# A loop's closing branch marked with a prefetch hint on five engines

## The chip, the cores and the metric

The kernel runs on one core of a Trainium2 chip. Its engines are TensorE (PE, whose weight loads the profile lists as PEld), VectorE (DVE), ScalarE (ACT), GpSimd (POOL) and SyncE (SP). Each has a sequencer of its own that takes its instructions in order, and semaphores bind the engines to each other. The metric is device time in microseconds (us) of one execution.

## The reference

The model embeds 32 images and 32 texts, normalizes, applies a dynamic convolution with softmax weights over nine taps, normalizes again, and sends each of the 10,656 tokens to two of eight experts with a capacity. The expert stage, around whose loop the change is made, computes this:

```python
logits = xf @ Wg
scores, idx = jax.lax.top_k(logits, TOP_K)
weights = jax.nn.softmax(scores, axis=-1)
...
    xg = xpad[buf]
    h = jnp.einsum('ecd,edh->ech', xg, W1)
    act = h[..., :H] * jax.nn.silu(h[..., H:])
    ye = jnp.einsum('ech,ehd->ecd', act, W2)
    wk = jnp.where(keep, weights[:, k], 0.0)
    w_buf = jnp.concatenate([wk, wpad_zero])[buf]
    out = out.at[buf.reshape(-1)].add((w_buf[..., None] * ye).reshape(E * capacity, D), mode='drop')
```

D is 192, H is 512 and there are 8 experts; products are made in fp16 halves, high and low, with sums in fp32.

## The kernel before

Two stages follow one another. The first takes the images and texts through the patches, the convolution and the routing, and writes each token into its slot in a buffer of the device's memory, expert_inputs. The second, the expert stage, works on that buffer in 92 tiles of 256 slots (two chunks of 128).

For each tile SP reads the tile's first row from a table, loads the slots transposed into xeT (four buffers) and their row numbers and weights into slot_meta. PE (`up`, lines 1526 to 1530) makes for each of four slices of the hidden width a gate product in bankG and an up product in bankU, five matmuls each. ACT applies silu to bankG, DVE multiplies with bankU, ACT and DVE split the product into a high and a low half, and PE (`down`, lines 1543 to 1545) multiplies with the second weights into bankY, one tile behind `up`. DVE scales by the slot's weight (line 1465) and POOL adds the rows into the output with an indirect DMA (line 1421). All experts' weights stay in SBUF in one tensor, expert_weights; which expert a tile belongs to is read at run time from the table tile_experts.

Every engine runs the same frame, `loop` (line 1352 on): the body of eight tiles is written out once for tiles 0 to 7, then comes a loop in hardware, `Fori` (line 1355), of NHALF = 9 passes over the same body, then one more body and a last one of four tiles, written out again. In the loop the fourth tile of a pass has one chunk in place of two. The loop is each engine's own: its counter is a register, its end an add and a compare-and-branch on that engine, and no engine waits for another at the turn except by the semaphores of the data. A body on PE begins with two loads of tile_experts (lines 1552 and 1555, for this pass's experts and for the last tile of the pass before), from which the weights' addresses of the first tile are worked out.

In the trace the add is ALU_OP, the closing branch COMPARE_BRANCH and the first register instruction of a pass FUSED_REGOPS, all of line 1355. Rows whose engine ends in q are of the engine's sequencer.

Of the kernel before, what the change touches and what calls it, by code (L numbers as in the profile page):

```python
# [29 lines left out]
NHALF = UNITS % 2 + E  # L30
# [31 lines left out]
def build(nc, x, txt, wpatch, tokb, dw, pw, pwb, akA, akB, akb, ptA, ptB, ptb, wg, wgpair, W1, W2,  # L62
# [19 lines left out]
    with top:  # L82
# [1237 lines left out]
        with st:  # L1320
# [31 lines left out]
            def loop(eng, body):  # L1352

                body(0, BODY)
                with eng.Fori(1, NHALF + 1) as i:
                    body(i, BODY)
                for i in range(NHALF + 1, LASTB):
                    body(i, BODY)
                return body(LASTB, NT - BODY * LASTB)
# [20 lines left out]
            @block.sync  # L1380
            def _(sp):
                def body(i, tiles):
                    for t in range(tiles):
                        n, b = BODY * i + t, t % NX
                        row = sp.value_load(one(tile_row, i, t), min_val=0, max_val=NS)
                        if isinstance(i, int) and i == 0 and t == 0:
                            sp.wait_ge(last_sent, 16 * TOPK * R)
                        wait(sp, up_ready, NJ * (n - NX + 1))
                        settled(sp)
                        nch = chunks(i, t)  # L1390
                        tile = xslots[bass.ds(row, nch * CHUNK), :]
                        sp.dma_start(xT[b][:, 0:3 * nch * CHUNK].rearrange("p (q s) -> p q s", q=3),
                                     tile[:, 0:META].bitcast(fp16), transpose=True).then_inc(xT_loaded[b], 16)
                        wait(sp, meta_done, n - NX + 1)
                        sp.dma_start(slot_meta[b][:, 0:nch, :], tile[:, META:XW].rearrange("(j p) f -> p j f", p=CHUNK))\
                          .then_inc(meta_loaded[b], 16)
                        if first_body(i) and t < 2:
                            load_w(sp, E - 2 + t, raw_of(E - 2 + t), w_loaded[2 + t])
                loop(sp, body)

            @block.gpsimd
            def _(pool):
                for n in range(R, TOPK * R):
                    scatter_rows(NG - 1, n, last_sent)
                nc.gpsimd.iota(unread[:, :], [[1, 1]], base=N, channel_multiplier=1).then_inc(unread_set, 1)
                pool.wait_ge(unread_set, 1)
                for v in range(NY):
                    pool.dma_start(begun[v:v + 1, :], tile_first[0:1, 0:BODY]).then_inc(added[v], 16)

                def body(i, tiles):  # L1410
                    for t in range(tiles):
                        n, v = BODY * i + t, t % NY
                        first = pool.value_load(one(tile_first, i, t), min_val=0, max_val=NT)
                        pool.wait_ge(y_evac, n + 1)
                        for v2 in range(NY):
                            pool.wait_ge(added[v2], 16 + ADD * ((first + NY - 1 - v2) // NY))
                        settled(pool)
                        for c in range(NCH):
                            real = c < chunks(i, t)
                            to = meta[t % NMETA][:, c, 0:1] if real else unread[:, 0:1]  # L1420
                            nc.gpsimd.indirect_dma_start(  # L1421
                                out=out[:, :], out_offset=bass.IndirectOffsetOnAxis(ap=to, axis=0),
                                in_=yb[v][:, c, :] if real else yb[v][0:SPARE, 0, :], in_offset=None,
                                compute_op=ALU.add).then_inc(added[v], 16)
                loop(pool, body)
                for v in range(NY):
                    pool.wait_ge(added[v], adds(v, 0, NT))

            @block.scalar
            def _(act):  # L1430
                def body(i, tiles):
                    for t in range(tiles):
                        n, v, s = BODY * i + t, t % 2, chunks(i, t) * CHUNK
                        if first_body(i) and t in SPLIT_AT:
                            e = SPLIT_AT[t]
                            if e >= E - 2:
                                act.wait_ge(w_loaded[e - E + 4], 64)
                            split_high(act, e, raw_of(e))

                        def high(j):  # L1440
                            act.wait_ge(prod_done, NJ * n + j + 1)
                            if j == 0:
                                wait(act, y_ready, n - 1)
                            nc.scalar.copy(hh[v][:, j, 0:s], hf[j % 2][:, 0:s]).then_inc(hi_done, 1)  # L1444
                        for j in range(NJ):
                            act.wait_ge(gate_ready, NJ * n + j + 1)
                            wait(act, prod_done, NJ * n + j - 1)
                            nc.scalar.activation(sg[j % 2][:, 0:s], bankG[j % 2][:, 0:s], ACT.Silu,  # L1448
                                                 scale=1 / WSCALE).then_inc(silu_done, 1)
                            if j:  # L1450
                                high(j - 1)
                        high(NJ - 1)
                loop(act, body)
# [195 lines left out]
```

## Time and profile before

| what | value |
|---|---|
| median of 3 timed runs | 1398.11 us (1396.71 to 1400.33) |
| span of the profiled execution | 1437.1 us |
| PE busy | 1152.1 us, 80% |
| DVE, ACT, POOL busy | 990.7, 571.0, 672.5 us |
| expert stage, PE's first to the span's end | from 831.2 us |
| nine passes of the loop, on PE | from 883.3 to 1341.4 us |

The profiled execution is one of its own, apart from the timed ones; the page gives its span and no other time of it. A busy PE counts matmuls whose ends are modelled. The loop's stretch is 458 of 1437 us. The rows below are of that stretch but for the first group; a window is a stretch in microseconds from the span's start.

### The profile page before, as it was taken

Reading aid. Unit: us, or ns where it says so; the run is one execution under the profiler, and the core shown is the slowest. Engines: PE = TensorE matmul, PEld = TensorE weight load, DVE = VectorE, ACT = ScalarE, POOL = GpSimd, SP = SyncE. Lnnn points to the kernel's source line nnn. Section 1 sums busy time; section 2 is a strip of 40 time slices with the busy share of each in tenths; the row PEclk is TensorE's granted clock in tenths of the full one; section 3 lists DMA queues with packets and bytes.
Section 4 is the critical chain, followed back from the end, with each engine's and each line's share of the span. In section 5 each row is a group of like instructions: output and inputs, shape, how many; then the busy total and the mean of one; then the engine's idle time right before and its main releaser. Section 6 shows DMA issues by size and latency. Waiting matters only on the chain. (4 is left out here: it accounts for less than half of the span.)

```text
span 1437.1 us, 32220 instructions
## 1 busy us (share of the span) xinstructions
PE 1152.1 (80%) x9280; PEld 959.0 (67%) x9281; DVE 990.7 (69%) x2207; ACT 571.0 (40%) x1685; POOL 672.5 (47%) x534
## 2 busy tenths in 40 slices
PE   5898796886779698675363089999999999999995
PEld 4676575665557576554233068888888888888995
DVE  5117938996979969699997367666666666666663
ACT  2433354544425354252124045444444444444442
POOL 1000220663655546375677626455545455454554
PEclk9899797997979889785685589999999999999998
DMA  9069994655626555454912174544444444444442
GB/s 312 7 171 323 329 320 136 177 162 130 187 91 187 132 153 133 108 141 123 308 45 65 54 138 57 64 63 51 61 64 53 61 63 56 59 59 58 65 63 29
DMA packets 210933, 174.42 MB, mean 121 GB/s; under 512 B 118233, under 2 KB 194439, under 8 KB 210849
## 3 DMA queue, kind: packets, MB, share of 16 engines
q1 hardware_dynamic: 166592, 114.66, 32.6%
q0 software_dynamic: 34000, 33.80, 14.4%
q10 hardware_dynamic: 10256, 24.88, 4.7%
q8 instruction: 47, 0.77, 0.2%
q14 instruction: 38, 0.30, 0.1%
HBM read 69.39 MB, written 87.89 MB: 109 GB/s over the span
## 5 line engine op out<-in xcount | busy, mean ns | idle before, releaser
L1421 POOL DMA_INDIRECT out<-yb,meta x175 | 287.6, 1644 | 302.0 <-DMA out<-yb,meta 173.7
L139 POOL DMA_INDIRECT expert_inputs<-slot_rows,slots x176 | 223.1, 1268 | 68.5 <-issue 59.1
L1448 ACT ACTIVATE silu<-bankG 128x256 f32<-128x256 f32 (+1 forms) x368 | 137.1, 373 | 295.6 <-PE bankG L1530 292.6
L1490 DVE TENSOR_TENSOR hidden<-silu,bankU 128x256 f32<-128x256 f32 (+1 forms) x368 | 150.0, 408 | 132.6 <-PE bankU L1530 84.0
L1183 PE MATMUL bankK<-normedT,conv_w 128*128 128x333 f16 x1296 | 229.9, 337 | 10.9 <-DVE normedT L752 5.6
L1183 PEld LDWEIGHTS bankK<-normedT,conv_w 128*128 128x128 f16 x1296 | 139.1, 110 | 82.5 <-DVE normedT L752 6.6
L810 DVE TENSOR_TENSOR hidden_group<-hidden_group,prod 128x960 f32<-128x960 f32 (+1 forms) x135 | 175.4, 1299 | 0.5
L792 DVE TENSOR_TENSOR prod<-window_values,kb 128x960 f32<-128x960 f32 (+1 forms) x135 | 173.4, 1291 | 3.4
L1543 PE MATMUL bankY<-expert_weights,hidden_high 128*128 x700 | 172.4, 246 | 0.9
L1544 PE MATMUL bankY<-expert_weights,hidden_high 128*128 x700 | 172.7, 247 | 0.0
L1545 PE MATMUL bankY<-expert_weights,hidden_low 128*128 x700 | 172.2, 246 | 0.0
L1444 ACT CAST hidden_high<-hidden 128x256 f16<-128x256 f32 (+1 forms) x368 | 142.9, 388 | 52.0 <-DVE hidden L1490 50.0
L1484 DVE TENSOR_TENSOR hidden_low<-hidden,hidden_high 128x256 f16<-128x256 f32 (+1 forms) x368 | 150.3, 408 | 13.4 <-ACT hidden_high L1444 1.5
L1526 PE MATMUL bankG<-xeT,expert_weights 128*128 128x256 f16 (+1 forms) x368 | 99.1, 269 | 59.4 <-DMA xeT<-expert_inputs 50.2
L421 POOL TENSOR_TENSOR tmp<-variance,pool_constants 128x6 f32<-128x6 f32 x16 | 8.4, 524 | 279.7 <-ACT normed L535 279.7
L1157 PE MATMUL bankH<-wp_sb,patches 128*128 128x192 f32 x768 | 129.6, 330 | 10.4 <-DMA tokb_sb<-in_tokb 10.4
L1157 PEld LDWEIGHTS bankH<-wp_sb,patches 128*128 128x128 f32 x768 | 127.4, 193 | 10.1 <-DMA tokb_sb<-in_tokb 10.1
L1465 DVE TENSOR_SCALAR yb<-bankY,slot_weight 128x192 f32<-128x192 f32 x175 | 65.3, 413 | 65.8 <-PE bankY L1545 65.8
L1526 PE MATMUL bankU<-xeT,expert_weights 128*128 128x256 f16 (+1 forms) x368 | 99.1, 269 | 0.1
L1529 PE MATMUL bankG<-xeT,expert_weights 128*128 128x256 f16 (+1 forms) x368 | 98.8, 269 | 0.0
L1528 PE MATMUL bankG<-xeT,expert_weights 128*128 128x256 f16 (+1 forms) x368 | 98.8, 268 | 0.0
L1530 PE MATMUL bankG<-xeT,expert_weights 128*128 128x256 f16 (+1 forms) x368 | 98.7, 268 | 0.0
(202 smaller groups left out, 2445.2 us busy)
## 6 DMA issues: line engine op xcount, KB each, us to landing
patches<-in_x SPq DMA_DIRECT2D x16, 1536.0 KB, 9.0
expert_inputs<-slot_rows ACTq DMA_DIRECT2D x6, 3430.0 KB, 20.1
token_rows<-rowbuf SPq DMA_DIRECT2D x32, 492.0 KB
window_values<-token_rows SPq DMA_DIRECT2D x32, 264.0 KB
hidden_group<-token_rows SPq DMA_DIRECT2D x32, 264.0 KB
window_values<-token_rows SPq DMA_DIRECT2D x32, 192.0 KB
kb<-token_rows SPq DMA_DIRECT2D x32, 148.5 KB
token_rows<-rowbuf SPq DMA_DIRECT2D x32, 148.0 KB
```

The source lines that it names most:

```text
L139: nc.gpsimd.indirect_dma_start(out=xslots[:, :], out_offset=bass.IndirectOffsetOnAxis(ap=idx[g % 2][:, k, r:r + 1], axis=0), in_=xrow[g % ...
L792: return V.tensor_tensor(to[:, 0:(hi - lo) * D].rearrange("p (a d) -> p a d", d=IPG), vx[g % 2][:, (lo + k) * D:(hi + k) * D].rearrange("p ...
L810: added[k] = done(V.tensor_tensor(acc, acc, prod[k % 2][:, 0:(hi - lo) * D], ALU.add))
L1157: mm = T_.matmul(bankH[c][:, m * D:(m + 1) * D], xb[u][:, m, kc * TI + c * 128:kc * TI + c * 128 + 128], wp_sb[:, kc, :], start=(kc == 0), ...
L1183: mm = T_.matmul(bankK[(u + t) % 2][:, 0:L], conv_w[:, t // 2, part_, k, :], qT[u][:, half, t, k:k + L], start=(n == 0), stop=(n == 3 * K ...
L1421: nc.gpsimd.indirect_dma_start(out=out[:, :], out_offset=bass.IndirectOffsetOnAxis(ap=to, axis=0), in_=yb[v][:, c, :] if real else yb[v][0 ...
L1484: V.tensor_tensor(hl[v][:, j, 0:s], hf[j % 2][:, 0:s], hh[v][:, j, 0:s], ALU.subtract)\
L1490: V.tensor_tensor(hf[j % 2][:, 0:s], sg[j % 2][:, 0:s], bankU[j][:, 0:s], ALU.mult)\
L1526: T_.matmul(o, w(0, lo), high, start=True, stop=False)
L1543: T_.matmul(o, hh[v][:, j, cs], w(0, j), start=(j == 0), stop=False)
L1544: T_.matmul(o, hh[v][:, j, cs], w(1, j), start=False, stop=False)
L1545: mm = T_.matmul(o, hl[v][:, j, cs], w(0, j), start=False, stop=(j == NJ - 1))
```

## The change

The loop is opened by the program's builder in place of the engine's handle, for the one engine that runs it, and with the option that marks the closing branch:

```diff
@@ -1352,7 +1352,7 @@
             def loop(eng, body):
 
                 body(0, BODY)
-                with eng.Fori(1, NHALF + 1) as i:
+                with nc.Fori(1, NHALF + 1, engines=bass.OrderedEngineSet([eng.engine]), hint_back_edge=True) as i:
                     body(i, BODY)
                 for i in range(NHALF + 1, LASTB):
                     body(i, BODY)
```

On PE, at the entry of the loop (the last `down` matmul of the written-out body, then the loop's first instructions):

```order
 L1545 MATMUL bankY<-expert_weights,hidden_low 128x192
 L1355 UNCONDITIONAL_BRANCH
+L1355 BRANCH_PREFETCH_HINT
 L1355 ISA
 L1552 TENSOR_LOAD tile_experts
```

The hint stands ahead of the register instruction and of the load of tile_experts; nothing else on PE has moved.

On DVE, at the same place (the scaling of a tile's result, then the loop's head):

```order
 L1465 TENSOR_SCALAR yb<-bankY,slot_weight 128x192 x2
 L1355 UNCONDITIONAL_BRANCH
+L1355 BRANCH_PREFETCH_HINT
 L1355 ISA
 L75 ISA
```

Here too the hint is one instruction more at the head. ACT, POOL and SP have it at the same place of their loops.

## Rows read from the trace of the kernel before

**Rows 1.** The page: span, and section 1: busy us (share) xinstructions.
```profile
span 1437.1 us, 32220 instructions
...
PE 1152.1 (80%) x9280; PEld 959.0 (67%) x9281; DVE 990.7 (69%) x2207; ACT 571.0 (40%) x1685; POOL 672.5 (47%) x534
```

**Rows 2.** Windows cut at PE's passes; columns as in the first line.
```profile
core 0: us, PE busy (x) PEld busy (x) DVE busy (x) ACT busy (x) POOL busy (x), PEclk, DMA share, GB/s
883.30:934.55 51.25, 50.62 (x504) 43.52 (x502) 31.61 (x105) 21.82 (x64) 24.49 (x16) 1.00 0.47 59
934.55:985.63 51.08, 49.99 (x503) 43.54 (x501) 31.65 (x105) 21.82 (x64) 26.59 (x17) 1.00 0.47 61
...
1290.66:1341.39 50.73, 49.91 (x503) 43.64 (x501) 31.66 (x105) 21.83 (x64) 26.51 (x18) 1.00 0.47 61
```

**Rows 3.** Waits of PE, 934 to 1342 us: in total, times, longest.
```profile
PE bankG L1526 <- issue: 6.4, 8, 1.0
```

**Rows 4.** Timeline of PE, second back-edge: start us, us, instruction, idle before.
```profile
986.92 0.25 PE L1545 MATMUL bankY<-expert_weights,hidden_low 128*128 x1
988.03 0.28 PE L1526 MATMUL bankG<-xeT,expert_weights 128*128 128x256 f16 x1 [0.87 <-issue]
```

**Rows 5.** Line 1355, 985 to 987 us: duration ns min/median/max, first and last start.
```profile
L1355 PEldq ALU_OP  x1: 32/32/32, 985.5 to 985.5; - x1
L1355 PEldq COMPARE_BRANCH  x1: 214/214/214, 985.6 to 985.6; - x1
...
L1355 PEldq FUSED_REGOPS  x1: 50/50/50, 985.9 to 985.9; - x1
```

**Rows 6.** Lines 1552 and 1555, 930 to 1335 us: the same columns.
```profile
L1552 PEldq TENSOR_LOAD <-tile_experts x8: 299/305/562, 935.0 to 1291.0; - x8
...
L1555 PEldq FUSED_REGOPS  x16: 46/98/151, 935.9 to 1292.2; - x16
L1555 PEldq TENSOR_LOAD <-tile_experts x8: 295/350/456, 936.0 to 1291.8; - x8
```

**Rows 7.** Waits of all engines, 934 to 1342 us.
```profile
ACT silu L1448 <- PE bankG L1530: 203.2, 244, 2.9
POOL out L1421 <- DMA out<-yb,meta: 122.9, 46, 3.7
DVE hidden L1490 <- PE bankU L1530: 62.7, 169, 1.1
...
DVE yb L1465 <- PE bankY L1545: 48.2, 56, 1.5
```

**Rows 8.** Line 1355, whole span: duration ns min/median/max, first and last start.
```profile
L1355 PEldq FUSED_REGOPS  x9: 50/50/50, 883.4 to 1290.9; - x9
...
L1355 SPq COMPARE_BRANCH  x9: 40/45/58, 911.1 to 1318.3; - x9
```

**Rows 9.** Line 1355 on PE, 930 to 1335 us: the eight branches taken.
```profile
L1355 PEldq ALU_OP  x8: 32/32/32, 934.4 to 1290.6; - x8
L1355 PEldq COMPARE_BRANCH  x8: 207/210/241, 934.5 to 1290.7; - x8
```

**Rows 10.** Line 1355 on PE, 1336 to 1353 us: the branch not taken.
```profile
L1355 PEldq COMPARE_BRANCH  x1: 76/76/76, 1341.4 to 1341.4; - x1
```

**Rows 11.** DMA queues, 840 to 930 us: packets, MB, share of 16 engines.
```profile
q8 instruction: 10, 0.16, 0.7%
q14 instruction: 6, 0.05, 0.2%
```

**Rows 12.** DMA queues, 940 to 1340 us, all that moved anything.
```profile
q0 software_dynamic: 17248, 11.71, 26.6%
q1 hardware_dynamic: 63952, 11.95, 18.6%
q8 instruction: 1, 0.02, 0.0%
```

**Rows 13.** DMA queues, 1341 to 1360 us.
```profile
q8 instruction: 1, 0.02, 0.4%
```

## The prediction

> **What bounds the kernel now.** I read the busy shares first, then the expert stage alone, since the change touches nothing ahead of it. The profiled execution has a span of 1437.1 us with PE busy 80% of it [rows 1]. The timed runs have a median of 1398.11 us, 39.0 us (2.7%) less; nothing shows which stage gave the difference, so I work out changes in microseconds and add them to the median as they are. The timed runs lie between 1396.71 and 1400.33, so 0.3% (4.2 us) is about what a measurement of this kernel can tell from no change.
>
> Next the windows, cut at PE's own passes through the loop. The second of the nine passes takes 51.08 us and the ninth 50.73, of which PE is busy 49.99 and 49.91, at a granted clock of 1.00 (2.4 GHz) [rows 2]. Through eight passes, 934 to 1342 us, the only idle time of PE that the waits list is 6.4 us in 8 pieces, each ahead of the first bankG matmul of a pass, each put down to "issue", none over 1.0 us [rows 3]. So PE sets the pace of the loop, and the one place where its sequencer is late is the top of a pass.
>
> The timeline of PE around the second back-edge shows it [rows 4]. The last bankY matmul starts at 986.92, lasts 0.25 us, and the first bankG matmul follows at 988.03, 0.87 us idle. The sequencer itself had left the old pass well before that: it branched at 985.6 and did the new pass's first register operation at 985.9 [rows 5], while matmuls of the old pass were still queued. What then fills the time is the body's own head: two loads of tile_experts (median 305 and 350 ns, up to 562) and some register operations of 46 to 151 ns [rows 6], all of which must be done before the weights' address is known. Each 0.1 us added to this head is 0.1 us for PE, and each taken from it is gained.
>
> On the other engines the same line has a cover. In the loop ACT waits 203.2 us for PE's bankG, DVE 62.7 us for bankU and 48.2 us for bankY, POOL 122.9 us for its own adds to land [rows 7]. SP runs ahead: its first back-edge is at 911.1 and PE's at 934.5 [rows 8], and no wait of PE for xeT is among the loop's waits [rows 3].
>
> **The change part by part.** It adds one instruction per engine at the first place of the loop body, and it says of the closing branch that it will be taken. Nothing else moves. So there are four terms.
>
> (1) The instruction itself. The trace has none of its kind. Its neighbours on PE's sequencer at the loop's line are the add (32 ns) and the register operation (50 ns) [rows 9], and the add starts 0.1 us ahead of the branch (985.5 and 985.6 [rows 5]). From above it is bounded by the longest thing at this place, a table load of 562 ns [rows 6]; from below by nothing, 0. I take 0.1 us, as it is nearest to the register operations. Nine passes (the rows list nine register operations of the loop's head on PE, 883.4 to 1290.9 [rows 8]) make 9 x 0.1 = 0.9 us, range 0 to 9 x 0.56 = 5.1 us, all on PE's path, because nothing covers the head of a pass. On DVE, ACT, POOL and SP the same 0.9 us lies under the waits of [rows 7]; without that cover it would be 0.9 us more, once, since they run side by side.
>
> (2) The taken branch. On PE eight of them have a median of 210 ns (207 to 241) [rows 9] and the ninth, which leaves the loop, 76 ns [rows 10]. If a hint made a taken branch as short as one not taken, it would save 8 x 134 ns = 1.07 us. That is the upper end for the branch itself, and 0 the lower one. I take 0, as what the hint would bring near has to be away first, and it is not, as the next term shows.
>
> (3) Instruction blocks. The queues of kind "instruction" tell when code is brought in. Where code is gone through for the first time, 840 to 930 us, with PE at the same kind of work as in the loop's later passes, q8 brings 10 blocks of 16 KB and q14 brings 6 packets [rows 11], so q8 brings one block per 9 us. A pass of 50.9 us that had to be brought in anew would need five or six, eight passes over forty. In the 400 us from 940 to 1340 q8 brings exactly one, and q14 none at all [rows 12]. So the loop's code stays on the engines from its first pass on, and there is no fetch at a back-edge that the hint could bring forward. I count 0.
>
> Here a rule of the Trainium skill speaks the other way: "Runtime: NRT & Kernel Launch", section "Instruction fetch mechanics", says that instructions stream through a small store without reuse and that a taken branch to a target outside of the two pages at hand stalls on a fetch. The trace doesn't agree for this loop: one block in 400 us, and a taken branch 134 ns longer than one not taken. By the rule the sum would come out at the fast rival below, by the rows it stays as it is.
>
> (4) The way out. The hint says "taken" in the ninth pass too, where it is wrong. If the engine then lacks the block behind the loop, PE stalls once. One block costs about 0.4% of 16 engines over 19 us, 1.2 us of packet time [rows 13]. So 0 to 1.2 us or somewhat more, once; I take 0, the lower end: it would be less than one part in a thousand either way, and q8's one packet inside the loop, which no pass before or after it needed, may well be the block behind the loop.
>
> Sum: 0.9 + 0 + 0 + 0 = 0.9 us. On the profiled execution that is 1437.1 to 1438.0, on the median 1398.11 to 1399.0 us. With all ends: from 1398.1 - 1.1 = 1397.0 to 1398.1 + 5.1 + 1.2 = 1404.4.
>
> **The rivals.**
>
> Faster: the heads of the passes are idle for want of code after all. For it: the idle time at the top is put down to "issue", where the profile shows nothing that PE waits for. Against it: the two table loads account for most of it, and no code is brought in. Its price cannot be more than all idle time there, 6.4 us in eight passes [rows 3]: 1398.1 - 6.4 = 1391.7 us. By the skill's rule named above, one block per back-edge at 1.0 us of packet time (0.7% of 16 engines over 90 us for ten blocks [rows 11]), eight times, an estimate of 8 us, gives much the same, 1390. I give this 0.05.
>
> Slower: the hint makes the engine bring in the loop's first block in every pass, though it is there, and something that the pass needs is put out for it or must wait for it. The place is PE's head of a pass, where the sequencer has no lead left. The price is one block each time, 1.0 to 1.2 us [rows 11, 13], in nine passes 9 to 11 us: 1407 to 1409 us. It decides from 0.5 us per pass on (4.2 us over nine). For it: a hint has to do something, and the trace cannot say whether the prefetcher looks first. Against it: such a fetch is a matter of one packet early in a 50.9 us pass, and from 883.30 to 934.55 us, where blocks keep arriving, PE is busy 50.62 of 51.25 us [rows 2]. I give this 0.11.
>
> Slower in another way: the hint waits until PE's queued matmuls are done. The sequencer's lead at that point is 1.27 us: its first register operation of the pass is at 985.9, the last queued matmul ends at 986.92 + 0.25 = 987.17 [rows 4, 5]. That lead would be lost in each of nine passes, 11 us, 1409 us. The sequencer's other register operations do not wait so. 0.04.
>
> No effect: the hint is dropped or ignored on the chip. Then the time is 1398.1 plus the slot of an instruction, within the forecast's own range and not to be told from it by the time.
>
> **How the numbers follow.** The forecast (with no effect, and with one stall at the exit at 1400.2) has 0.80, its own range 1396 to 1403. The fast rival has 0.05, the two slow ones 0.15. A fifth of the chance may fall outside of the range, and runs scatter by some 2 us to each side, so I take 1395 to 1407. Within 0.3% means 1393.9 to 1402.3. Of the forecast's 0.80, about 0.02 lies above (a hint as slow as a table load) and 0.01 below by scatter. That gives faster 0.06, same 0.77, slower 0.17.
>
> **What would show it.** In the profile of the changed kernel each engine should have nine hint instructions of about 0.05 us. The passes of PE should take 50.7 to 51.2 us, PE's waits on "issue" should come to 6.4 to 7.5 us in eight passes, the taken branch should stay near 210 ns, and the instruction queues should stay near empty from 940 to 1340. A q8 count of eight or more there, or five or six per pass, would show that the hint starts fetches; if PE's idle time at the head then grows to 2 us, the slow rival holds. Idle time near 0 at the head would show the fast one. A stall of PE soon after its exit from the loop would show the wrong guess of the ninth pass. The forecast is wrong if the pass's period moves by more than 0.5 us.

## The result and the profile after

The changed kernel takes 1403.58 us (1402.60 to 1405.91, six runs) against 1398.11 us; the ratio is 1.0040, with a 95% interval of 1.0029 to 1.0051. That is 5.5 us slower: inside the range of 1395 to 1407 us that was given, but past the 0.3% within which the forecast put the time.

The profile of before has a span of 1437.1 us, much of whose surplus lies ahead of the expert stage (its first expert matmul is at 831 us, against 788 us here). For comparisons I therefore use a second execution of the kernel before, taken with the experiments and called the control: its span is 1394.9 us, its first expert matmul is at 789 us, and its median 1398.13 us.

The windows of the changed kernel, as in [rows 2]: its third pass and its ninth on PE, then passes two to nine as one, then from PE's exit of the loop to the end of the span.

```profile
943.05:994.23 51.18, 50.15 (x503) 43.51 (x501) 31.68 (x105) 21.80 (x64) 25.52 (x17) 1.00 0.44 59
1250.33:1301.54 51.21, 50.19 (x503) 43.44 (x501) 31.65 (x105) 21.80 (x64) 26.31 (x17) 1.00 0.45 60
891.87:1301.54 409.67, 401.48 (x4003) 347.80 (x4001) 253.81 (x826) 174.41 (x512) 204.20 (x129) 1.00 0.44 59
1301.54:1400.81 99.27, 80.94 (x811) 72.78 (x808) 51.73 (x163) 34.14 (x97) 45.70 (x29) 0.94 0.40 49
```

The same for the control, without the single passes:

```profile
892.50:1299.17 406.67, 399.61 (x4003) 348.82 (x4001) 253.15 (x826) 174.56 (x512) 206.87 (x130) 1.00 0.46 59
1299.17:1394.92 95.75, 80.38 (x811) 73.42 (x808) 51.94 (x163) 34.25 (x97) 45.72 (x29) 0.93 0.42 51
```

The eight passes take 409.67 us, 3.00 us more than the control's 406.67, and the code behind the loop 99.27 us, 3.52 more. A pass is 51.2 us where it was 50.8. The two spans differ by 5.9 us; PE's first pass (51.60 against 51.36 us) and the body ahead of the loop (52.28 against 52.07) give 0.24 and 0.21 more, and what lies ahead of the stage gives 1.1 us back, which no edit explains. In the eight passes PE's busy time rises too, from 399.61 to 401.48 us, with 4003 matmuls in both. So only about a third of what a pass lost is idle time at its head. The waits of PE in passes two to nine show that third, in answer to [rows 3]; the control first, the changed kernel second:

```profile
PE bankG L1526 <- issue: 6.3, 8, 0.9
```

```profile
PE bankG L1526 <- issue: 7.3, 8, 1.0
```

The line of the loop on PE, for the turns from 930 to 1300 us, answers to [rows 9]. The hint is the third row:

```profile
L1355 PEldq ALU_OP  x7: 32/32/32, 943.0 to 1250.2; - x7
L1355 PEldq COMPARE_BRANCH  x7: 228/228/233, 943.0 to 1250.3; - x7
L1355 PEldq BRANCH_PREFETCH_HINT  x7: 31/31/31, 943.4 to 1250.6; - x7
```

The hint takes 31 ns, as cheap as the add. The taken branch is longer than before, 228 ns against 210. And the queues of code, from 900 to 1300 us, answer to [rows 12]: only the data's queues are left.

```profile
q0 software_dynamic: 17007, 11.53, 26.4%
q1 hardware_dynamic: 63952, 11.95, 17.5%
```

No block is fetched in the loop. The one block of 16 KB that q8 brought there before is missing too; it comes behind the exit, where q8 has two packets from 1301 to 1320 us and had one at that place of the kernel before [rows 13].

What is lost behind the loop lies in two places. At the end, POOL's last branch and the drain it leads to, first of the control, then of the changed kernel (duration in ns, then the start in us):

```profile
L1320 POOLq COMPARE_BRANCH  x1: 41/41/41, 1391.6 to 1391.6; - x1
L1320 POOLq DRAIN  x1: 2922/2922/2922, 1391.8 to 1391.8; - x1
```

```profile
L1320 POOLq COMPARE_BRANCH  x1: 57/57/57, 1395.0 to 1395.0; - x1
L1320 POOLq DRAIN  x1: 2999/2999/2999, 1397.6 to 1397.6; - x1
```

```profile
q14 instruction: 2, 0.02, 0.8%
```

The other place is in the body behind the loop. It shows on PE as one wait:

```profile
1331.17 0.27 PE L1530 MATMUL bankU<-xeT,expert_weights 128*128 128x256 f16 x1
1332.05 0.28 PE L1526 MATMUL bankG<-xeT,expert_weights 128*128 128x256 f16 x1 [0.60 <-ACT silu L1448]
```

But it begins on DVE. The waits of all engines from 1324 to 1333 us, the first two rows:

```profile
DVE hidden L1490 <- issue: 3.9, 1, 3.9
ACT hidden_high L1444 <- DVE hidden L1490: 3.7, 2, 3.2
```

DVE's wait on a semaphore ends at 1326.24 us and its next product (line 1490) starts at 1329.88; in the 3.64 us between them DVE's sequencer shows nothing, and q14 brings a block at 1327.88. In the control q14 brings one at the same place and DVE has no such gap. ACT waits up to 3.2 us for DVE's product, so its next silu ends only at 1331.91, and PE's sequencer, which needs that silu before it may write the bank again, goes on at 1331.95. 0.60 us of this reaches the matmuls.

The Trainium skill has a rule that bears on the first place: "Runtime: NRT & Kernel Launch", section "Instruction fetch mechanics", says that a taken branch whose target is not in the pages at hand forces a fetch before the engine can go on. POOL's end looks like it, at 2.55 us with a block in them, though the trace does not tell whether that branch is taken; the loop's own branches never paid such a wait (POOL's next instruction starts 0.25 us after one), and DVE's gap stands at no branch.

### The profile page after: what moved, and what is told of

Its sections match the earlier page's. It is cut to its first block and busy times, and to the rows that moved or that the text cites. A ratio compares the mean times of both kernels' runs of the same rounds, so it can differ in the third digit from the quotient of the medians.

```text
span 1400.8 us, 32265 instructions
## 1 busy us (share of the span) xinstructions
PE 1129.8 (81%) x9280; PEld 940.9 (67%) x9281; DVE 987.9 (71%) x2207; ACT 569.5 (41%) x1685; POOL 678.7 (48%) x534
## 5 line engine op out<-in xcount | busy, mean ns | idle before, releaser
L139 POOL DMA_INDIRECT expert_inputs<-slot_rows,slots x176 | 227.1, 1290 | 69.2 <-issue 59.7
L1183 PE MATMUL bankK<-normedT,conv_w 128*128 128x333 f16 x1296 | 218.6, 325 | 15.5 <-DVE normedT L752 10.2
L1183 PEld LDWEIGHTS bankK<-normedT,conv_w 128*128 128x128 f16 x1296 | 134.4, 106 | 81.2 <-DVE normedT L752 12.0
```

Of the source, the lines that this page charges most:

```text
L139: nc.gpsimd.indirect_dma_start(out=xslots[:, :], out_offset=bass.IndirectOffsetOnAxis(ap=idx[g % 2][:, k, r:r + 1], axis=0), in_=xrow[g % ...
L1183: mm = T_.matmul(bankK[(u + t) % 2][:, 0:L], conv_w[:, t // 2, part_, k, :], qT[u][:, half, t, k:k + L], start=(n == 0), stop=(n == 3 * K ...
```

## The experiments

Two theories at first. One: the hint itself costs, by its slot, by something it does to the sequencer, and by its wrong guess at the exit. Two: the hint only moves the code behind it by one slot of a fetch block, and any instruction there would cost the same.

**The control.** The kernel before, unchanged.

> The kernel before, once more, unchanged, for a trace of an execution near the median. Both theories: 1.000 of the time before; PE's passes through the loop about 50.8 us, from PE's exit of the loop to the end of the span 95.7 us. If the passes here take 51.2 us, the longer passes of the changed kernel are no effect of the hint.

Measured 1398.13 us, ratio 1.0004 (0.9995 to 1.0012). Its mean pass is 50.83 us and its tail, from PE's exit of the loop to the end of the span, 95.75 us, so the longer passes and the longer tail are no chance of the first profile.

**One slot without a hint.**

```diff
                 with eng.Fori(1, NHALF + 1) as i:
-                    body(i, BODY)
+                    settled(eng); body(i, BODY)
```

`settled` adds one register move (37 ns on PE) at the head of each pass; its increment of a semaphore, for which nobody waits, rides on the next instruction. Every engine's loop grows by one instruction, as with the hint.

> One register move at the head of the loop on every engine, in place of the hint: the same number of instruction slots, no hint. Theory 1 (the hint itself costs): 1.0005 to 1.001 (9 x 0.1 us at PE's head), no stall behind the loop, POOL's last branch followed by its drain within 0.3 us. Theory 2 (the place of the code in its blocks costs): 1.003 to 1.005 like the changed kernel, with PE silent for about 2 us in the body behind the loop and 2.4 us between POOL's last branch and its drain.

Measured 1398.72 us, 1.0005 (0.9992 to 1.0018). Passes two to nine, the stretch behind the exit, and PE's waits in the loop:

```profile
894.27:1302.11 407.84, 399.58 (x4003) 348.71 (x4001) 253.51 (x826) 174.35 (x512) 205.34 (x130) 1.00 0.46 59
1302.11:1397.72 95.61, 80.37 (x811) 73.34 (x808) 51.87 (x163) 34.31 (x97) 45.75 (x29) 0.95 0.41 51
```

```profile
PE bankG L1526 <- issue: 7.4, 8, 1.0
```

The head pays as with the hint: 7.4 us idle against the control's 6.3. But PE's busy time stays at 399.58 us, and behind the loop nothing is lost. Theory two falls. Of the changed kernel's 0.38 us per pass, 0.15 (50.98 against 50.83) is the slot at the head, and the rest belongs to the hint.

**The hint on PE alone, and on all but PE.**

```diff
-                with eng.Fori(1, NHALF + 1) as i:
+                with nc.Fori(1, NHALF + 1, engines=bass.OrderedEngineSet([eng.engine]), hint_back_edge=eng.engine == mybir.EngineType.PE) as i:
```

(and `!=` for the others).

> The hint on PE alone. Theory 1: 1.003, made of 9 x 0.36 us in the passes and about 1 us behind the loop, and no 2.4 us at POOL's end. Theory 2: about 1.002, the same of PE's stall behind the loop, and POOL's end as before.

> The hint on DVE, ACT, POOL and SP, not on PE. Theory 1: 1.0015 to 1.002, the 2.4 us at POOL's end alone, PE's passes as before. Theory 2: the same 2.4 us, from POOL's code standing one slot later; the run with one slot and no hint tells the two apart.

On PE alone: 1402.97 us, 1.0029 (1.0016 to 1.0042). On the others: 1401.15 us, 1.0023 (1.0007 to 1.0039). Passes two to nine and the stretch behind the exit, PE alone first, then the others:

```profile
896.37:1306.05 409.68, 401.49 (x4003) 347.76 (x4001) 253.59 (x826) 174.57 (x512) 206.47 (x130) 1.00 0.45 59
1306.05:1402.26 96.21, 80.47 (x811) 73.22 (x808) 51.91 (x163) 34.24 (x97) 45.81 (x29) 0.94 0.40 51
```

```profile
896.38:1302.99 406.61, 399.60 (x4003) 348.79 (x4001) 253.37 (x826) 174.41 (x512) 207.38 (x130) 1.00 0.46 59
1302.99:1401.59 98.60, 80.69 (x811) 72.96 (x808) 51.75 (x163) 34.15 (x97) 45.83 (x29) 0.93 0.41 49
```

The two losses part cleanly. PE's own hint makes the loop longer (409.68 us, busy 401.49) and adds only 0.46 us behind it. The hint of the four others leaves the loop at 406.61 us and adds 2.85 us behind it. DVE's gap goes with them too: its wait for "issue" behind the loop is 3.4 us with the others' hints and absent with PE's alone. So of the 1 us behind the loop that was expected of PE's own hint 0.46 came, and none of it is PE's wait in that body.

**POOL alone, and DVE, ACT and SP alone.** The same edit, with the condition `== mybir.EngineType.Pool`, and with `not in` PE and Pool.

> The hint on POOL alone. If the 2.5 us between POOL's last branch and its drain belong to POOL's own hint: they are there, the loop keeps its 458.0 us on PE, and the time is 1.0018. If they come from another engine's hint (the four share a queue for code): POOL's end stays at 0.17 us and the time at 1.000.

> The hint on DVE, ACT and SP alone. The same two cases the other way round: 1.000 to 1.0005 with POOL's end at 0.17 us and at most 0.3 us lost behind the loop, or 1.0018 with POOL's end at 2.5 us.

POOL alone: 1400.05 us, 1.0014 (0.9999 to 1.0029). The three: 1397.79 us, 1.0001 (0.9986 to 1.0017). POOL's branch and drain, for POOL alone and then for the three:

```profile
L1320 POOLq COMPARE_BRANCH  x1: 57/57/57, 1391.4 to 1391.4; - x1
L1320 POOLq DRAIN  x1: 2926/2926/2926, 1391.6 to 1391.6; - x1
```

```profile
L1320 POOLq COMPARE_BRANCH  x1: 41/41/41, 1392.0 to 1392.0; - x1
L1320 POOLq DRAIN  x1: 2993/2993/2993, 1392.5 to 1392.5; - x1
```

Neither shows the wait of 2.5 us ahead of the drain: the trace with POOL's own hint has 0.2 us there, the trace with the three others 0.5. But POOL's own hint has a price, and it lies behind the last instruction that the profile shows. The span has ended at 1394.8 us, and q14 still brings a block, at 1396.95 (window 1394 to 1400 us):

```profile
q14 instruction: 1, 0.01, 0.4%
```

The timed runs show its price. Each of the ten with POOL's hint takes 3.85 to 4.18 us more than its core's span, where the kernel before, measured beside them, takes 1.96 to 2.13 more. So POOL's hint costs about 2.0 us by itself, and the 1.9 us of the timed 1.0014 are these, though its interval just reaches 1 (inside the span nothing is lost: eight passes 406.73 us, tail 95.60). The first expectation was right about POOL and its time, and wrong about the place.

With the three others, DVE's wait for "issue" behind the loop is 3.1 us, and it makes the tile in which it falls 0.13 us longer on PE; the tail is 96.04 us, within what was expected.

**The hint on PE at the end of the pass.** The loop is written out for PE, so that the hint's place can be chosen:

```diff
+                        i = nc.snap(count, min_val=1, max_val=NHALF)
+                        body(i, BODY)
+                        at = eng.mark_branch_hint_location()
+                        nc.regs_alu(count, count, 1, op=ALU.add)
+                        eng.br_lt(count, NHALF + 1, on_true=name + "_loop", on_false=name + "_end")\
+                           .branch_hint(at)
```

> The hint on PE alone, carried out at the end of each pass, just ahead of the add and the branch, in place of the head. If a hint that stands armed slows PE's sequencer throughout the pass: passes of 50.95 to 51.0 us as with one plain slot, the small waits of 154 ns between register operations stay at 154 ns, time 1.001. If each hint costs its 0.38 us wherever it stands: passes of 51.2 us, 165 ns, time 1.003.

Measured 1399.37 us, 1.0006 (0.9990 to 1.0022). Passes two to nine and PE's waits:

```profile
894.48:1302.44 407.96, 399.66 (x4002) 348.73 (x4001) 253.18 (x825) 174.32 (x512) 205.65 (x129) 1.00 0.45 59
```

```profile
PE bankG L1540 <- issue: 7.4, 8, 1.1
```

Here the same hint costs what a plain slot costs: 7.4 us idle at the heads, and PE's busy time is back at 399.66 us. So the second part of the price is not the instruction, but that it stands armed (given, with its branch still to come) while the pass runs.

What it does there can be seen in the starts of PE's register operations. In `up`, lines 1526 to 1530, most neighbouring register operations start 124 or 125 ns apart, and now and then one comes later. My count of these differences in passes two to nine, out of 1712 pairs, by their size in ns:

```
                              134-135  145-146  154-155  165-166
control                            52        0      116        0
one slot, no hint                  52        0      122        0
hint on all but PE                 52        0      116        0
hint on PE, end of the pass        50        0      118        1
hint on PE, head of the pass        0       54        2      122
the changed kernel                  0       55        2      122
```

About as many delays occur in each, but under an armed hint each is 11 ns longer (145 for 134, 165 for 154). Where this is paid can be read from the time between the first `up` matmuls of neighbouring tiles, as means over eight passes. Against the run with one slot, the changed kernel's first tile of a pass is longer by 0.055 us, the fourth (the short one) by 0.057, the fifth by 0.045 and the sixth by 0.085. The second, third and seventh agree to 1 ns, though they have 18 to 22 such delays in eight passes as well. So the delays cost nothing in some tiles and stretch the matmuls' pace in others, at the head of the pass and from the short tile on; that PE's sequencer has no lead in these is my reading. With the eighth tile, shorter by 0.014, the four make the 0.23 us of a pass.

**The hint exact on POOL, and exact on all engines.** A register says "taken" in eight passes and "not taken" in the ninth:

```diff
+                    ends = eng.alloc_register(name + "_ends")
+                    eng.reg_alu(ends, count[eng.engine], NHALF, ALU.is_ge)
+                    at = eng.mark_branch_hint_location()
+                    body(i, BODY)
+                    nc.regs_alu(count, count, 1, op=ALU.add)
+                    eng.br_lt(count, NHALF + 1, on_true=name + "_loop", on_false=name + "_end").branch_hint(at, ends)
```

> The hint on POOL alone, with a register that says taken in eight passes and not taken in the ninth. If the 2.5 us at POOL's end come from the wrong guess at the exit: POOL's last branch is followed by its drain within 0.2 to 0.5 us and the time is 1.000. If they come from any hint in the loop: 2.5 us and 1.0018.

> The hint on all five engines, with a register that says taken in eight passes and not taken in the ninth. If what is lost behind the loop comes from the wrong guess at the exit: passes still 51.2 us (the hint stands armed in eight of them), but 95.8 to 96.2 us from exit to end and POOL's drain 0.2 to 0.5 us after its branch; time 1.0025. If any hint on POOL together with the others costs it: 98.5 to 99.3 us and 1.004.

On POOL: 1397.47 us, 0.9998 (0.9979 to 1.0017). The 2 us of POOL's plain hint are gone: the ten executions take 1.93 to 2.02 us more than their spans, and q14 brings nothing behind the span's end. On all: 1403.05 us, 1.0038 (1.0022 to 1.0054). Windows of the third pass, the ninth, passes two to nine and the tail, and POOL's end:

```profile
942.99:994.19 51.20, 50.12 (x503) 43.51 (x501) 31.69 (x105) 21.82 (x64) 25.46 (x17) 1.00 0.44 58
1250.68:1301.75 51.07, 49.99 (x503) 43.54 (x501) 31.68 (x105) 21.82 (x64) 26.66 (x18) 1.00 0.48 61
891.72:1301.75 410.03, 401.27 (x4003) 348.04 (x4001) 253.62 (x826) 174.56 (x512) 204.03 (x129) 1.00 0.45 59
1301.75:1397.92 96.17, 80.48 (x811) 73.27 (x808) 51.91 (x163) 34.29 (x97) 46.09 (x29) 0.93 0.40 51
```

```profile
L1320 POOLq COMPARE_BRANCH  x1: 53/53/53, 1394.2 to 1394.2; - x1
L1320 POOLq DRAIN  x1: 2993/2993/2993, 1394.7 to 1394.7; - x1
```

The tail is 96.17 us in place of 99.27, POOL's drain follows after 0.5 us, and DVE's gap and PE's wait in the body behind the loop are gone. What was lost behind the loop was, but for 0.4 us, the price of the wrong guess (the exact loop also has a register operation more at its head, but the run with one slot had no such waits). PE's own wrong guess cost nothing that can be seen: with the plain hint on PE alone the tail is 96.21 us, as long as with the exact one. The eight passes keep their price (410.03 us), and the ninth, the one in which the hint says "not taken", shows its own cause: 51.07 us with 49.99 busy against 51.20 with 50.12 in the third, and its late register operations are 7 of 134 and 19 of 154 ns, none of 145 or 165, where the pass before has 7 of 145 and 19 of 165. The time is at the upper side of what was expected (1.0025 lies in the interval).

**The changed kernel again.**

> The changed kernel once more, for a second trace of it. If its two stalls behind the loop belong to the program: PE silent for about 2 us some 28 to 30 us behind the exit, POOL's drain 2.5 us after its last branch, 99.3 us from exit to end. If either was chance: 96 to 98.5 us. The passes stay at 51.2 us in both cases.

One execution, 1404.96 us. Passes two to nine and the tail, and POOL's end:

```profile
894.64:1304.09 409.45, 401.48 (x4003) 347.77 (x4001) 253.79 (x826) 174.59 (x512) 205.52 (x130) 1.00 0.45 59
1304.09:1403.17 99.08, 80.97 (x811) 72.83 (x808) 51.68 (x163) 34.19 (x97) 45.96 (x29) 0.92 0.41 49
```

```profile
L1320 POOLq COMPARE_BRANCH  x1: 57/57/57, 1397.3 to 1397.3; - x1
L1320 POOLq DRAIN  x1: 2999/2999/2999, 1399.9 to 1399.9; - x1
```

Passes, tail and POOL's wait are the same. DVE's gap comes at the same place, 3.32 us in place of 3.64, and 0.29 us of it reaches PE's matmuls in place of 0.60, so its size varies.

**The head of the pass shortened, without a hint.** The experiments say that each 0.1 us at PE's head counts, and the kernel before has a load there that it can do without: the weights' address of the last tile of the pass before, which PE had in a register when that pass ended.

```diff
+                kept = pe.alloc_register("kept_weights")
...
                     if not first_body(i):
-                        earlier = pe.value_load(tile_experts[0:1, bass.ds(i - 1, 1)], min_val=0, max_val=E ** BODY - 1)
-                        before = weights_of(earlier, BODY - 1)
+                        before = pe.snap(kept, min_val=0, max_val=(E - 1) * 2 * WROW)
...
                         before = at
+                    pe.reg_mov(kept, before)
                     return before
```

> No hint. The second table load at PE's head of a pass is left out: the weights' address of the last tile stays in a register over the back-edge. If the head of the pass is PE's one bare place, as the prediction read it: idle time ahead of the first bankG falls from 0.78 us to 0.1 or less per pass, passes of 50.1 to 50.3 us, time 0.995 to 0.996. If the sequencer's lost lead only shows up later in the first tile: passes of 50.5 to 50.8 us, time 0.998 to 1.000.

Measured 1388.15 us, 0.9929 (0.9913 to 0.9944): 9.7 us faster than the kernel before, more than expected. Windows of the third pass, passes two to nine and the tail:

```profile
942.14:992.08 49.94, 49.94 (x503) 43.53 (x501) 31.72 (x105) 21.80 (x64) 25.64 (x17) 1.00 0.49 60
892.23:1291.24 399.01, 398.80 (x4003) 348.10 (x4001) 253.45 (x826) 174.49 (x512) 205.43 (x130) 1.00 0.47 60
1291.24:1385.83 94.59, 79.66 (x811) 74.01 (x808) 51.94 (x163) 34.25 (x97) 46.28 (x29) 0.94 0.43 51
```

No wait of PE is listed in these passes. Of the 7.66 us that eight passes gained, 6.85 are idle time of PE (7.06 down to 0.21) and 0.81 busy time; 1.16 us more came from the two written-out bodies behind the loop, which had the same load.

**The shortened head with the hint on PE.** Both edits together.

> The second table load left out as in the run before, and the hint on PE at the head of its loop. If the hint's price is paid at a head without lead alone: the shorter head gives the sequencer its lead back, and passes stay at 49.9 to 50.0 us, time 0.993. If it is paid wherever the sequencer sets the pace (an armed hint slows it there too): passes of 50.1 to 50.25 us, time 0.995 to 0.996, and the 165 ns waits are there again.

Measured 1390.26 us, 0.9951 (0.9936 to 0.9967). Passes two to nine and PE's waits:

```profile
892.97:1294.56 401.59, 400.71 (x4003) 347.52 (x4001) 253.63 (x826) 174.55 (x512) 204.53 (x130) 1.00 0.45 60
```

```profile
PE bankG L1526 <- issue: 0.3, 1, 0.3
```

The heads stay nearly covered (0.3 us in the waits; by the windows PE is idle 0.88 us in eight passes, 0.21 without the hint), and yet the passes take 2.58 us more than without the hint, 1.9 of it as PE's busy time (400.71 against 398.80). Late register operations are 140 of 165 ns here against 144 of 154 in the run without the hint. So the price of an armed hint does not need a bare head.

## Why the prediction was right or wrong

The forecast was 1399.0 us with no change as the likeliest, and 1403.58 came out. The range held it, but by luck: it lies past the forecast's own range of 1396 to 1403, and the wider one was set for two slow rivals, neither of which happened. The likeliest case did not happen either.

**What bounds the loop: right, but not all of it.** PE sets the pace, and its sequencer is late at the head of the pass. But the head was called the one place where it is late, as the waits list no other, and that step failed: delays of 11 ns in the sequencer lengthen the first, fourth, fifth and sixth tiles by 0.24 us per pass together, and they show as PE's busy time. The run with one slot charged PE 0.15 us per pass where 0.1 was read, and the run with the shortened head took all of the idle time away, and more.

**Term 1, the instruction: right in place, and short.** Taken at 0.1 us per pass and 0.9 in nine. The slot alone costs 0.15 per pass. What the term left out is the time in which the hint stands armed: 0.38 less 0.15, 0.23 us per pass. From the loop's start on PE to its exit, nine passes, the changed kernel takes 461.28 us, the run with one slot 459.27 and the control 458.03: 1.24 us for the slot and 2.01 for the armed hint. So the term measures 3.25 us, inside its bounds of 0 to 5.1 but over three times the value taken. The mistake was to look for the price of an instruction in its own duration alone; 31 ns is near the 0.05 us that was expected, and not the price.

**Term 2, the taken branch: wrong in sign.** It was bounded by 0 and a gain of 1.07 us. It grew from 208 to 228 ns at the loop's turns, and the one not taken from 76 to 88. Part of that needs no hint: with one slot alone they are 215 and 83 ns. It is 0.02 us per pass, within what term 1 was measured at.

**Term 3, blocks: right.** No fetch in the loop, before or after, that a pass waits for, and no gain.

**Term 4, the way out: mis-sized, and looked for on the wrong engine.** Taken at 0, with 1.2 us or somewhat more as its other end, for PE. The tail became 3.5 us longer: 2.4 us at POOL's end, 0.9 in the tile in which PE waits behind DVE's gap, and 0.3 in the first tile behind the loop, with 0.1 gained elsewhere. PE, which the term was written for, paid nothing that can be seen for its own wrong guess. DVE and POOL were not considered: DVE's gap of 3.6 us was long enough to reach PE by way of ACT, and POOL ends the chain of the kernel, so that nothing covers a stall there. The exact hint, which took 3.1 us of it away, shows the wrong guess as the cause.

**The rivals.** The fast one had no part in it: with no code to fetch in time there was nothing to win, and by the rule of the Trainium skill that was weighed there a stall per turn should have vanished. The slow one by a block per pass did not happen (q8 brings none in the loop), nor did the one by waiting for the queued matmuls (the hint takes 31 ns, and the idle heads grew by 0.13 us, not 1.27). The change became slower by a mechanism that none of them named. The test "by more than 0.5 us per pass" was set too wide as well: 0.38 us and a tail were enough.

**What stays open.** Whether DVE's gap needs DVE's own hint is not separated: all four traces in which DVE, ACT and SP carry the plain hint have a wait of 3.1 to 3.9 us there, and the others none, but the three were never hinted apart. Nor is it shown why POOL's wait stands ahead of its drain when other engines are hinted too (2.55 to 2.7 us in three traces) and behind the last profiled instruction when POOL alone is. The late register operations of PE come on a beat: of the 187 distances between neighbouring ones in the control's eight passes, 107 are 8 or 9 operations of the sequencer and most others about a multiple of that. What beats so, and why an armed hint adds 11 ns each time, is not shown; only that it does, and that it stops in the pass in which the hint is withdrawn.

## What to carry to other kernels

Before a loop is given a prefetch hint, the queues of code should be read over one of its passes: if they bring nothing, as here, the hint has nothing to win and costs its slot at the head, a slower sequencer while it is armed, and stalls behind a guess that is wrong once, on whichever engines carry it. On PE it was cheapest late in the pass (whether a hint that late can still win something, no run here shows), and on a loop with a known last pass a register can say so. A price that falls behind the profile's last instruction shows in the timed runs, and not in the span. And where a profile shows an engine idle at a loop's head for "issue", the cheaper cure is to take instructions off that head: one table load less gave 0.7%.

## What had not been expected of the hardware

- An armed hint slows the sequencer that carries it: late register operations of 154 ns become 165 and those of 134 become 145, at unchanged counts (116 and 122 of 1712 pairs).
- On PE a branch that carries a hint is longer, taken (228 ns against 208) and not taken (88 against 76); with one slot and no hint it is 215 and 83.
- The wrong guess is not paid at the exit but later: by DVE 23 us behind its own exit, where q14 brings a block, and by POOL at its last branch, 83 us behind its own, or, where POOL alone is hinted, behind the last instruction that the profile shows.
- With the hint at the head of PE's loop, plain or exact, the one block that q8 brought during the loop without it comes 2.6 to 3.3 us behind the exit (2.9 in the changed kernel, 3.3 in its second trace).
